# A 64-row matmul made 128 rows deep with zeros: the query products of a split-precision cross-attention

## The chip, the cores and the metric

The kernel runs on one core of one Trainium2 chip. The metric is the time of one execution on the device in microseconds. A kernel is timed several times on the same chip, and the median is given.

## The reference

A decoder layer in float32 on `x` of 16 batches x 256 tokens x 512 channels: causal self-attention, then cross-attention to a context of 256 tokens per batch, then a mixture of experts, each on a layer-normed input and added to `x`. The change touches cross-attention alone:

```python
kv_c = kv @ W_kvc                 # 128 channels
q_c = q @ W_dq                    # 192 channels (QC)
q_nope = (q_c @ W_uq).reshape(b, lq, H, HD)      # 16 heads x 128
q_rope = rope((q_c @ W_qr).reshape(b, lq, H, R)) # 16 heads x 64
k_nope = (kv_c @ W_uk).reshape(b, lk, H, HD)
v      = (kv_c @ W_uv).reshape(b, lk, H, HD)
k_rope = rope(kv_c @ W_kr)
scores = (q_nope . k_nope + q_rope . k_rope) / sqrt(HD + R)
scores = where(seg - 8 <= key <= seg, scores, -1e30)
out    = softmax(scores) @ v, heads joined, @ W_o
```

The query latent `q_c` has 192 channels, which is one and a half times the 128 rows that a matmul can contract.

## The kernel before

The three parts run one after the other, each as a block with its own instruction streams for PE, ScalarE (ACT), VectorE (DVE), GpSimd (POOL) and SyncE, which meet only by semaphores. The order on each engine is written out by hand.

*Split precision.* Every float32 operand is kept as two tiles, `_hi` (rounded by a copy on ACT) and `_lo` (the rest, by a subtraction on DVE or POOL). A product is three matmuls in the same bank: hi x hi, hi x lo, lo x hi (the helper `product`, lines 93 to 95).

*Folded weights.* `W_uq` and `W_uk` are multiplied once ahead of the loop into `wa`, and `W_uv` with `W_o` into `wvo`, so a head's query product goes straight from the 192-channel latent to the key's 128-channel latent. `wr` holds `W_qr`, each column twice.

*The second chunk of 192.* Channels 0 to 127 are chunk 0 of the tiles. Channels 128 to 191 are chunk 1, and the kernel stores them twice. `wdq` has these 64 columns twice, so `qc_hi[:, 1, :]` holds the same 64 channels in rows 0 to 63 and again in rows 64 to 127, and so does `qc_lo`. The weights' chunk 1 is stacked: rows 0 to 63 are the high part, rows 64 to 127 the low part (`stacked`, line 622, and `chunks`, line 668). One 128-row matmul of this chunk with `qc_hi` (line 1188) thus makes hi x hi and lo x hi together. What is left, the weights' high part with `qc_lo`, is a matmul of 64 rows (line 1189). It is the only 64-row matmul of the loop.

*One query product* (`query`, line 1182) is so ten matmuls of 256 columns: for the rotary bank `b_qr_ps` and then for the plain bank `b_qa_ps`, lines 93, 94, 95, 1188, 1189. The last one's semaphore releases DVE's `rotated` (line 983, rotary) or ACT's copy (line 882, plain).

*The loop.* A hardware loop of 16 iterations, one batch each, over 16 heads; a "unit" is one head of one batch. In a unit PE runs `scores(h + 1)` (12 matmuls), `probs_t(h)` (4 transposes, line 1212), `query(h + 2)`, `projected(h - 1)` (6 matmuls of 512 columns into `b_o_ps`) and `mixed(h)` (6 matmuls into `b_z_ps`). Unit 0 has no `projected`. After unit 13 the end of the batch is written out: the next batch's layer norm is transposed, its latents are made, the last heads are finished, and `query` runs for heads 0 and 1 of the next batch, with the rotated keys of that batch between (`rotated_keys`, lines 966 to 976; `scores` waits for `kr_lo`).

*The chain beside PE.* `scores(h + 1)` is masked on DVE (line 995), its exponentials are taken on ACT (line 888), then ACT copies the rotary query to `b_qr_hi` (line 880), POOL subtracts for `b_qr_lo` (line 1111), and the next `scores` waits for it (`qr_lo`). DVE normalises the probabilities (line 1006) before their transposes. At the end of a batch DVE adds the result to the residual (line 1073), in its queue ahead of the next batch's `masked(1)`.

Of the kernel before, what the change touches and what calls it, by code (L numbers as in the profile page):

```python
# [6 lines left out]
F32 = mybir.dt.float32  # L7
# [4 lines left out]
ALU = mybir.AluOpType  # L12
# [3 lines left out]
P = 128  # L16
B, S, D = 16, 256, 512
# [73 lines left out]
def product(pe, out, lhs, rhs, first, last):  # L91

    pe.matmul(out, lhs[0], rhs[0], start=first, stop=False)  # L93
    pe.matmul(out, lhs[0], rhs[1], start=False, stop=False)  # L94
    return pe.matmul(out, lhs[1], rhs[0], start=False, stop=last)  # L95
# [506 lines left out]
def cross_attention(nc, x1, ctx_t, seg_cols, w_kvc, w_dq, uq_t, w_qr, uk_t, kr_uv, uv_t, w_o, trig, rot_cs, key_ids,  # L602
# [8 lines left out]
    with ExitStack() as outer:  # L611
# [8 lines left out]
        QT = QC - P  # L620
# [24 lines left out]
        with ExitStack() as ctx:  # L645
# [75 lines left out]
            @block.scalar  # L721
            def _(act):
                act.wait_ge(plain_in, 96)
                for raw, _, hi, _, _ in plain:
                    act.activation(hi, raw, ACT.Copy).then_inc(plain_hi, 1)
                for n, (bank, _, hi, _, _) in enumerate(folded):
                    act.wait_ge(fold_mm, n + 1)
                    act.activation(hi, bank, ACT.Copy).then_inc(fold_hi, 1)

            @block.vector  # L730
            def _(v):
                v.wait_ge(plain_in, 96)
                for n, (raw, rows, _, hi, lo) in enumerate(plain):
                    v.wait_ge(plain_hi, n + 1)
                    v.tensor_tensor(lo, raw[rows], hi.bitcast(F32), ALU.subtract)
                for n, (bank, rows, _, hi, lo) in enumerate(folded):
                    v.wait_ge(fold_hi, n + 1)
                    v.tensor_tensor(lo, bank[rows], hi.bitcast(F32), ALU.subtract).then_inc(fold_lo, 1)
# [25 lines left out]
        with ExitStack() as ctx:  # L764
# [5 lines left out]
            def pb(name, shape):  # L770
                return ctx.enter_context(nc.psum_tensor("b_" + name, shape, F32))
# [5 lines left out]
            def parts(name, shape):  # L777
                return sb(name + "_hi", shape, F32R), sb(name + "_lo", shape, F32R)
# [6 lines left out]
            xt, ct, qc = parts("xt", [P, DC, S]), parts("ct", [P, DC, S]), parts("qc", [P, QCC, S])  # L785
# [11 lines left out]
            qa_ps, qr_ps, s_ps, t_ps, z_ps, x_ps = (pb(n, [P, 512]) for n in ("qa_ps", "qr_ps", "s_ps", "t_ps", "z_ps",  # L797
                                                                              "x_ps"))
# [139 lines left out]
            def _(v):  # L938
                for s in (qa_lo, qr_rot, s_masked, p_inv, p_norm, pt_lo, z_lo, out_ready, ln_chain):
                    v.sem_inc(s, SEED)  # L940
                v.tensor_copy(segf[:], segi[:]).then_inc(seg_float, 1)
                v.wait_ge(seg_float, 1)
                v.tensor_scalar(segmid[:], segf[:], -float(LOOKBACK // 2), None, ALU.add).then_inc(seg_ready, 1)
# [15 lines left out]

                def query_latent(batch):  # L960
                    v.wait_ge(qc_hi, batch.done(1, 1))
                    v.tensor_tensor(qc[1][:].rearrange("p c t -> p (c t)"), qr_ps[:],
                                    qc[0][:].rearrange("p c t -> p (c t)").bitcast(F32),
                                    ALU.subtract).then_inc(qc_lo, 1)

                def rotated_keys(batch):
# [55 lines left out]
                norm_t(first, 1)  # L1022
                latent(first)
                query_latent(first)
                rotated_keys(first)
                rotated_keys_lo(first)
# [8 lines left out]
                with v.Fori(0, B) as i:  # L1035
# [18 lines left out]
                    norm_t(nxt, 1)  # L1054
                    normalize(unit, H - 1)
                    query_latent(nxt)
                    mixed(unit, H - 2)
                    probs_t(unit, H - 1)
# [74 lines left out]
            def _(pe):  # L1133
# [48 lines left out]
                def query(unit, h, head):  # L1182
                    for bank, free, w, done in ((qr_ps, qr_rot, wr, qr_mm), (qa_ps, qa_lo, wa, qa_mm)):
                        pe.wait_ge(free, unit.done(h - 1))
                        cols = slice(head * L, (head + 1) * L)
                        product(pe, bank[:, 0:S], (w[0][:, 0, cols], w[1][:, cols]), [a[:, 0, :] for a in qc], True,
                                False)
                        pe.matmul(bank[:, 0:S], w[0][:, 1, cols], qc[0][:, 1, :], start=False, stop=False)
                        pe.matmul(bank[:, 0:S], w[0][0:QT, 1, cols], qc[1][0:QT, 1, :], start=False,  # L1189
                                  stop=True).then_inc(done, 1)  # L1190

                def scores(unit, h):
# [42 lines left out]
                rotated_keys(first)  # L1235
                pe.wait_ge(qc_lo, 1)
                query(unit, 0, 0)
                query(unit, 1, 1)
                pe.wait_ge(kr_lo, 1)
                scores(unit, 0)  # L1240
                latent_rows(first)
                with pe.Fori(0, B) as i:
                    val = Values(pe, i)
                    unit, now, nxt = Unit(val), Batch(val, 0), Batch(val, 1)
                    for h in range(H - 2):
                        scores(unit, h + 1)
                        probs_t(unit, h)
                        query(unit, h + 2, h + 2)
                        if h == 0:
                            pe.wait_ge(kn_ready, now.done(1, 1))  # L1250
                        if h == 1:
                            pe.wait_ge(out_ready, now.done(1, SEED))
                        if h >= 1:
                            projected(unit, h - 1)
                        mixed(unit, h)
# [858 lines left out]
```

## Time and profile before

| what | value |
|---|---|
| time, median of 3 runs | 3506.41 us (3506.02 to 3506.43) |
| the profiled execution's own time, by its span from the first to the last instruction | 3562.6 us |
| PE busy | 3317.8 us (93%), 22252 matmuls |
| DVE busy | 2145.5 us (60%) |
| ACT busy | 1587.4 us (45%) |
| POOL busy | 561.0 us (16%) |
| mean granted TensorE clock | 0.956 of full |

Cross-attention's loop takes from about 1335 to 2960 us of the span. Matmuls are pipelined: a matmul's record is longer than its share of the array, so the records overlap, and the cost of one in a stream is read from start to start. PEld is the load of the stationary operand. "Idle before" in square brackets names what ended the engine's wait.

### The profile page before, as it was taken

The numbers are of one execution on the slowest core, as the hardware profiler recorded it, in microseconds if no ns is written. First come the engines' busy times: TensorE is split into PE (matmuls) and PEld (weight loads), VectorE is DVE, ScalarE is ACT, GpSimd is POOL, SyncE is SP. The second block draws the span as 40 slices with busy tenths as digits, with TensorE's granted clock in tenths as the row PEclk, the third lists the DMA queues.
The fourth block names the chain that finished last, engine by engine and source line by source line (L and its number), as shares of the span: only waits on it lengthen the run. The fifth ranks groups of instructions, "written<-read, shape, count | busy, mean of one in ns | idle before, by whom it ended". The sixth has DMA issues, their size and how long they took to land. (4 is left out here: it accounts for less than half of the span.)

```text
span 3562.6 us, 64803 instructions
## 1 busy us (share of the span) xinstructions
PE 3317.8 (93%) x22252; PEld 2987.1 (84%) x22252; DVE 2145.5 (60%) x7091; ACT 1587.4 (45%) x4443; POOL 561.0 (16%) x606
## 2 busy tenths in 40 slices
PE   5999999999999959999999999999999996892598
PEld 5999999999999948888888888888888886882597
DVE  5666666666666646666666666666666665572232
ACT  4554445545444534444444444444444443440244
POOL 1000000000000012211111222111112220005156
PEclk9999999999999979999999999999999996696799
DMA  3000000000000040000000000000000005112266
GB/s 121 18 18 24 29 18 18 18 18 35 18 18 18 18 157 1 24 24 24 24 24 11 12 24 24 24 24 24 24 12 12 24 24 195 38 50 82 92 162 152
DMA packets 86431, 148.77 MB, mean 42 GB/s; under 512 B 9934, under 2 KB 23630, under 8 KB 85888
## 3 DMA queue, kind: packets, MB, share of 16 engines
q1 hardware_dynamic: 76240, 131.46, 10.5%
q0 software_dynamic: 10160, 16.93, 2.2%
q8 instruction: 15, 0.25, 0.0%
q14 instruction: 16, 0.13, 0.0%
HBM read 96.96 MB, written 60.70 MB: 44 GB/s over the span
## 5 line engine op out<-in xcount | busy, mean ns | idle before, releaser
L1111 POOL TENSOR_TENSOR b_qr_lo<-b_tq,b_qr_hi 128x256 fp32r<-128x256 f32 x258 | 191.3, 742 | 1268.3 <-ACT b_qr_hi L880 1268.3
L995 DVE CUSTOM_DVE_ANT_0 b_pr<-b_s_ps,b_mask 128x256 f32<-128x256 f32 x514 | 197.8, 422 | 200.5 <-PE b_s_ps L95 200.4
L894 ACT ACTIVATE b_pt_hi<-b_t_ps 128x512 fp32r<-128x512 f32 x256 | 153.5, 599 | 317.5 <-PE b_t_ps L1212 316.6
L898 ACT ACTIVATE b_z_hi<-b_z_ps 128x256 fp32r<-128x256 f32 x256 | 98.4, 384 | 412.7 <-PE b_z_ps L95 411.1
L888 ACT ACTIVATE b_pr<-b_pr,b_top 128x256 f32<-128x256 f32 x514 | 257.1, 502 | 3.6 <-DVE b_top L995 3.4
L320 ACT ACTIVATE a_pr<-a_pr,a_top 128x128 f32<-128x128 f32 x257 | 103.4, 402 | 290.7 <-DVE a_top L406 290.7
L93 PE MATMUL b_o_ps<-b_wvo_hi,b_z_hi 128*128 128x512 f32 x512 | 227.5, 444 | 0.0
L486 POOL TENSOR_TENSOR a_res<-a_res,a_bp 128x512 f32<-128x512 f32 x32 | 40.8, 1299 | 1113.0 <-DMA a_res<-in_x 1113.0
L1006 DVE TENSOR_SCALAR b_pr<-b_pr,b_rinv 128x256 f32<-128x256 f32 x514 | 204.1, 438 | 9.1
L95 PE MATMUL a_o_ps<-a_wp_hi,a_y_lo 128*128 128x512 f32 x512 | 202.7, 396 | 0.0
L95 PE MATMUL b_o_ps<-b_wvo_hi,b_z_lo 128*128 128x512 f32 x512 | 201.7, 394 | 0.0
L94 PE MATMUL a_o_ps<-a_wp_lo,a_y_hi 128*128 128x512 f32 x512 | 201.5, 394 | 0.0
L93 PE MATMUL a_o_ps<-a_wp_hi,a_y_hi 128*128 128x512 f32 x512 | 201.5, 394 | 0.0
L94 PE MATMUL b_o_ps<-b_wvo_lo,b_z_hi 128*128 128x512 f32 x512 | 201.0, 393 | 0.0
L1017 DVE TENSOR_TENSOR b_z_lo<-b_z_ps,b_z_hi 128x256 fp32r<-128x256 f32 x256 | 108.5, 424 | 126.5 <-ACT b_z_hi L898 126.5
L93 PE MATMUL a_s_ps<-a_kt_hi,a_q_hi 128*128 128x128 f32 (+1 forms) x514 | 164.3, 320 | 15.2 <-DVE a_wp_lo L249 15.2
L987 DVE TENSOR_TENSOR b_q_lo<-b_qa_ps,b_q_hi 128x256 fp32r<-128x256 f32 x258 | 109.3, 424 | 112.0 <-ACT b_q_hi L882 112.0
L1011 DVE TENSOR_TENSOR b_pt_lo<-b_t_ps,b_pt_hi 128x512 fp32r<-128x512 f32 x256 | 174.3, 681 | 1.9
L93 PE MATMUL a_q_ps<-a_xt_hi,a_wd_hi 128*128 128x256 f32 x516 | 153.0, 297 | 2.9 <-issue 2.9
L1212 PE MATMUL b_t_ps<-b_ident,b_pr 128*128 128x128 f32 x1024 | 153.4, 272 | 0.1
L983 DVE TENSOR_TENSOR b_tq<-b_qr_ps,b_qtrig 128x256 f32<-128x256 f32 x258 | 109.4, 424 | 68.9 <-PE b_qr_ps L1189 68.7
L93 PE MATMUL a_x_ps<-a_xt_hi,a_wd_hi 128*128 128x256 f32 x516 | 150.8, 292 | 0.0
(364 smaller groups left out, 11803.6 us busy)
## 6 DMA issues: line engine op xcount, KB each, us to landing
e_xin<-xg SPq DMA_DIRECT2D x8, 1300.0 KB, 9.5
xg<-s_zeros SPq DMA_DIRECT2D x7, 1300.0 KB, 16.0
a_xin<-in_x SPq DMA_DIRECT2D x17, 512.0 KB, 3.3
b_xin<-x SPq DMA_DIRECT2D x17, 512.0 KB, 3.6
b_ctr<-in_ctx_t SPq DMA_DIRECT2D x17, 512.0 KB, 4.8
a_res<-in_x SPq DMA_DIRECT2D x16, 512.0 KB, 4.1
x<-a_res SPq DMA_DIRECT2D x16, 512.0 KB, 2.7
b_res<-x SPq DMA_DIRECT2D x16, 512.0 KB, 5.5
```

The costliest lines, as they stand in the source:

```text
L93: pe.matmul(out, lhs[0], rhs[0], start=first, stop=False)
L94: pe.matmul(out, lhs[0], rhs[1], start=False, stop=False)
L95: return pe.matmul(out, lhs[1], rhs[0], start=False, stop=last)
L888: last = act.activation(pr[n][:, t, :], pr[n][:, t, :], ACT.Exp, bias=top[n][:, t:t + 1], scale=-1.0, accum_out=rsum[n][:, t:t + 1])
L894: act.activation(pt[0][:].rearrange("p k t -> p (k t)"), t_ps[:], ACT.Copy).then_inc(pt_hi, 1)
L983: v.tensor_tensor(tq[h % 2][:], qr_ps[:, 0:S], qtrig[:], ALU.mult).then_inc(qr_rot, 1)
L987: v.tensor_tensor(q[h % 2][1][:], qa_ps[:, 0:S], q[h % 2][0][:].bitcast(F32), ALU.subtract).then_inc(qa_lo, 1)
L995: last = v.tensor_tensor_reduce(out=pr[n][:, t, :], in0=s_ps[:, t * S:(t + 1) * S], in1=mask[:, t, :], scale=-scale, scalar=3e38, op0=ALU.add,
L1006: last = v.tensor_scalar(pr[n][:, t, :], pr[n][:, t, :], rinv[n][:, t:t + 1], None, ALU.mult)
L1011: v.tensor_tensor(pt[1][:].rearrange("p k t -> p (k t)"), t_ps[:], pt[0][:].rearrange("p k t -> p (k t)").bitcast(F32), ALU.subtract).then ...
L1111: g.tensor_tensor(qr[h % 2][1][:], tq[h % 2][:], qr[h % 2][0][:].bitcast(F32), ALU.subtract).then_inc(qr_lo, 1)
L1212: last = pe.transpose(t_ps[:, at:at + P], pr[n][:, t, k * P:(k + 1) * P], ident[:])
```

## The change

The 64-row matmul becomes one of 128 rows. Its stationary operand is then the same full tile as line 1188's (high part over low part). Rows 64 to 127 of the moving tile `qc_lo`, chunk 1, are set to zero once ahead of the loop, so that the weights' low part adds nothing. To keep them zero, DVE's subtraction of `query_latent`, one instruction of 128 x 512 before, is written as two: 128 x 256 for chunk 0, and 64 x 256 for rows 0 to 63 of chunk 1. It runs once a batch. No other instruction is changed or moved.

```diff
--- before.py
+++ after.py
@@ -938,6 +938,7 @@
             def _(v):
                 for s in (qa_lo, qr_rot, s_masked, p_inv, p_norm, pt_lo, z_lo, out_ready, ln_chain):
                     v.sem_inc(s, SEED)
+                v.memset(qc[1][QT:P, 1, :].bitcast(F32), 0.0)
                 v.tensor_copy(segf[:], segi[:]).then_inc(seg_float, 1)
                 v.wait_ge(seg_float, 1)
                 v.tensor_scalar(segmid[:], segf[:], -float(LOOKBACK // 2), None, ALU.add).then_inc(seg_ready, 1)
@@ -959,8 +960,8 @@
 
                 def query_latent(batch):
                     v.wait_ge(qc_hi, batch.done(1, 1))
-                    v.tensor_tensor(qc[1][:].rearrange("p c t -> p (c t)"), qr_ps[:],
-                                    qc[0][:].rearrange("p c t -> p (c t)").bitcast(F32),
+                    v.tensor_tensor(qc[1][:, 0, :], qr_ps[:, 0:S], qc[0][:, 0, :].bitcast(F32), ALU.subtract)
+                    v.tensor_tensor(qc[1][0:QT, 1, :], qr_ps[0:QT, S:2 * S], qc[0][0:QT, 1, :].bitcast(F32),
                                     ALU.subtract).then_inc(qc_lo, 1)
 
                 def rotated_keys(batch):
@@ -1186,7 +1187,7 @@
                         product(pe, bank[:, 0:S], (w[0][:, 0, cols], w[1][:, cols]), [a[:, 0, :] for a in qc], True,
                                 False)
                         pe.matmul(bank[:, 0:S], w[0][:, 1, cols], qc[0][:, 1, :], start=False, stop=False)
-                        pe.matmul(bank[:, 0:S], w[0][0:QT, 1, cols], qc[1][0:QT, 1, :], start=False,
+                        pe.matmul(bank[:, 0:S], w[0][:, 1, cols], qc[1][:, 1, :], start=False,
                                   stop=True).then_inc(done, 1)
 
                 def scores(unit, h):
```

## Rows read from the trace of the kernel before

**Rows 1.** Busy time by stretch, the loop of cross-attention (stretch, length, then engine busy and count).
```profile
1335.00:2960.00 1625.00, 1620.88 (x10562) 1416.35 (x10562) 1049.25 (x3287) 731.00 (x2172) 325.07 (x431) 1.00 0.06 19
```
**Rows 2.** Waits of PE's matmuls in 1330 to 2960 us (total, times, longest).
```profile
PE b_z_ps L93 <- DVE b_pt_lo L1011: 3.6, 16, 0.2
```
**Rows 3.** Lines L1188 and L1189, rotary bank (ns min/median/max, first and last start).
```profile
L1188 PEld LDWEIGHTS b_qr_ps<-b_qc_hi,b_wr_hi x258: 188/193/252, 1331.3 to 2965.5; 128*128 128x128 f32 x129
L1188 PE MATMUL b_qr_ps<-b_qc_hi,b_wr_hi x258: 276/276/415, 1331.4 to 2965.6; 128*128 128x256 f32 x129
```
**Rows 4.** The same view of line L1189.
```profile
L1189 PEld LDWEIGHTS b_qr_ps<-b_qc_lo,b_wr_hi x258: 182/183/286, 1331.6 to 2965.9; 64*128 64x128 f32 x129
L1189 PE MATMUL b_qr_ps<-b_qc_lo,b_wr_hi x258: 379/382/580, 1331.6 to 2965.9; 64*128 64x256 f32 x129
```
**Rows 5.** Timeline of one ordinary unit, PE and PEld (start us, us, engine, what).
```profile
2005.61 0.36 PE L93 MATMUL b_qr_ps<-b_qc_hi,b_wr_hi 128*128 128x256 f32 x1
...
2005.81 0.28 PE L94 MATMUL b_qr_ps<-b_qc_lo,b_wr_hi 128*128 128x256 f32 x1
...
2006.05 0.28 PE L1188 MATMUL b_qr_ps<-b_qc_hi,b_wr_hi 128*128 128x256 f32 x1
...
2006.26 0.38 PE L1189 MATMUL b_qr_ps<-b_qc_lo,b_wr_hi 64*128 64x256 f32 x1
...
2006.57 0.38 PE L93 MATMUL b_qa_ps<-b_qc_hi,b_wa_hi 128*128 128x256 f32 x1
2006.68 0.19 PEld L94 LDWEIGHTS b_qa_ps<-b_qc_lo,b_wa_hi 128*128 128x128 f32 x1
...
2006.79 0.28 PE L94 MATMUL b_qa_ps<-b_qc_lo,b_wa_hi 128*128 128x256 f32 x1
...
2007.55 0.50 PE L93 MATMUL b_o_ps<-b_wvo_hi,b_z_hi 128*128 128x512 f32 x1
...
2007.88 0.39 PE L94 MATMUL b_o_ps<-b_wvo_lo,b_z_hi 128*128 128x512 f32 x1
...
2008.11 0.40 PE L95 MATMUL b_o_ps<-b_wvo_hi,b_z_lo 128*128 128x512 f32 x1
...
2009.63 0.28 PE L95 MATMUL b_z_ps<-b_pt_hi,b_kn_lo 128*128 128x256 f32 x1
...
2009.75 0.28 PE L93 MATMUL b_s_ps<-b_kt_hi,b_q_hi 128*128 128x256 f32 x1
...
2011.54 0.36 PE L93 MATMUL b_qr_ps<-b_qc_hi,b_wr_hi 128*128 128x256 f32 x1
```
**Rows 6.** Timeline of the same unit, the other engines.
```profile
2005.61 0.43 DVE L995 CUSTOM_DVE_ANT_0 b_pr<-b_s_ps,b_mask 128x256 f32<-128x256 f32 x1 [0.68 <-PE b_s_ps L95]
...
2007.42 0.40 ACT L880 ACTIVATE b_qr_hi<-b_tq 128x256 fp32r<-128x256 f32 x1
...
2007.90 0.74 POOL L1111 TENSOR_TENSOR b_qr_lo<-b_tq,b_qr_hi 128x256 fp32r<-128x256 f32 x1 [1.74 <-ACT b_qr_hi L880]
...
2008.66 1.09 DVE L1006 TENSOR_SCALAR b_pr<-b_pr,b_rinv 128x256 f32<-128x256 f32 x2
```
**Rows 7.** Timeline where one batch meets the next.
```profile
1434.13 0.42 DVE L983 TENSOR_TENSOR b_tq<-b_qr_ps,b_qtrig 128x256 f32<-128x256 f32 x1 [0.18 <-PE b_qr_ps L1189]
...
1436.59 0.42 DVE L975 TENSOR_TENSOR b_kr_lo<-b_pr,b_kr_hi 128x256 fp32r<-128x256 f32 x1
...
1437.25 0.36 PE L93 MATMUL b_s_ps<-b_kt_hi,b_q_hi 128*128 128x256 f32 x1
```
**Rows 8.** Timeline, the next batch's first unit.
```profile
1442.85 1.28 DVE L1073 TENSOR_TENSOR b_res<-b_o_ps,b_res 128x512 f32<-128x512 f32 x2
...
1444.33 0.42 DVE L995 CUSTOM_DVE_ANT_0 b_pr<-b_s_ps,b_mask 128x256 f32<-128x256 f32 x1 [0.20 <-PE b_s_ps L95]
...
1446.62 0.74 POOL L1111 TENSOR_TENSOR b_qr_lo<-b_tq,b_qr_hi 128x256 fp32r<-128x256 f32 x1 [5.15 <-ACT b_qr_hi L880]
...
1447.51 0.36 PE L93 MATMUL b_s_ps<-b_kt_hi,b_q_hi 128*128 128x256 f32 x1
```

## The prediction, made before the changed kernel ran

> **What bounds the kernel now.** I read the busy time by stretch first. In cross-attention's loop PE is busy for 1620.88 of 1625 us at the full granted clock (1.00, the 2.4 GHz level), DVE for 1049 us, ACT for 731 us [rows 1]. PE bounds this part. Then PE's waits: over the loop there is only one that comes back, that of `mixed` for `b_pt_lo` in each batch's unit 0, 16 times and 3.6 us in all [rows 2]. So nothing but PE's own stream sets the pace, and what the stream is made of has to be read from start to start, since the records overlap.
>
> The two lines of the change come next. L1188 (128 rows) and L1189 (64 rows) both stream 256 columns, 258 times for each bank. The 64-row record is the longer: 382 ns against 276 ns [rows 3, 4]. That is not yet a cost, for a record is longer than its share of the array. The timeline of one unit shows the cost [rows 5]. An ordinary 256-column matmul follows the one before it after 0.12 us, also where the bank and the operands change: the last of `b_z_ps` at 2009.63, the first of `b_s_ps` at 2009.75. Round the 64-row one it is otherwise. From L1188 to L1189 it takes 0.21 us (2006.05 to 2006.26), from there to the next bank's L93 0.31 us (2006.57), and from that one to L94 0.22 us (2006.79). That is 0.74 us for three steps that cost 0.36 us elsewhere.
>
> **What the change removes.** I check this over the whole query product. From its L94 at 2005.81 to `projected`'s L94 at 2007.88 is 2.07 us [rows 5]. It is nine steps of 256 columns and one of 512. At the ordinary 0.12 us and 0.23 us (2007.88 to 2008.11) they would take 9 x 0.12 + 0.23 = 1.31 us. So a query product carries 0.76 us of hesitation, 0.38 us for each of its two 64-row matmuls. Repeated weights are not the cause: L93 and L94 share their stationary tile too and stand 0.12 us apart in ordinary places. Nor is the semaphore at the end of a group, since the last of `b_z_ps` has one as well. What is left is the row count, which goes up to 128 with the change. I therefore cost the new L1189 as an ordinary matmul: its load may grow from 183 to 193 ns, as L1188's [rows 3, 4], and such loads lie beside the matmul before.
>
> The Trainium skill, TensorE: Matmul & The Clock Gate, section on packing small matmuls, says that a weight load overlaps matmuls in flight only when its row group differs. By that a full 128-row load could not overlap at all, the deeper matmul would gain nothing, and the change would be worth 0. The trace disagrees: the load for L94 starts at 2006.68, 0.11 us into the 0.38 us record of L93, with all 128 rows in both [rows 5]. The Trainium skill, TensorEngine Tiling (Array Packing), section Tiling Modes, says that a change of tiling mode drains the engine. Were it a full drain, each 64-row matmul would cost (0.28 - 0.12) + (0.38 - 0.12) = 0.42 us by the records, or 217 us for 516 of them. The rows give 0.38, and I stay with them.
>
> The gross sum: a batch issues 16 query products, 256 in the loop and 2 ahead of it. 258 x 0.76 = 196 us.
>
> **What of it stays on the path.** An ordinary unit (units 1 to 13, which issue 13 query products) lasts from 2005.61 to 2011.54, 5.93 us [rows 5]. After the change PE alone would need 5.93 - 0.76 = 5.17 us. Is another chain longer than that? The chain is `masked` on DVE, the exponentials and `b_qr_hi` on ACT, `b_qr_lo` on POOL, the next `scores`. In this unit `masked` starts at 2005.61, ACT's copy at 2007.42 (it is behind the exponentials, so it doesn't come sooner when the rotary bank is ready sooner), and POOL ends at 2007.90 + 0.74 = 2008.64 [rows 6]. PE can start 0.15 us behind POOL's end: in unit 0 POOL ends at 1446.62 + 0.74 = 1447.36 and `scores` starts at 1447.51 [rows 8]. So the earliest start here is 2008.79. `scores` starts at 2009.75 now and would at 2008.99: 0.20 us of cover is left. The normalised probabilities end at 2008.66 + 1.09 = 2009.75 [rows 6], and their transposes would begin at about 2010.4, twelve steps behind that start. DVE idles 0.68 us before `masked` [rows 6], so an occasional layer norm piece fits. Units 1 to 13 keep the full 0.76 us: 13 x 0.76 = 9.9 us a batch.
>
> Unit 0 keeps nothing. It has no `projected`, and there `scores` already starts 0.15 us behind POOL [rows 8]: its period is the chain's own. Its 0.76 us is lost.
>
> Where the batches meet two products remain, heads 0 and 1 of the next batch. `scores` of head 0 starts at 1437.25, 0.24 us behind the end of `b_kr_lo` (1436.59 + 0.42) [rows 7]; it waits for the rotated keys. These stand in DVE's queue behind `rotated`, which itself waits for the rotary L1189 and starts at 1434.13. An ordinary L1189 would start 0.09 us earlier and its record be 0.10 us shorter, so this chain moves up by 0.19 us, not by 0.76. The second product is then cut in full, but DVE's residual sum stands in the queue ahead of `masked(1)`: it ends at 1442.85 + 1.28 = 1444.13, and `masked` starts at 1444.33 [rows 8]. That is 0.20 us of room, plus what the sum itself moves up: at least the 0.19 us, and some more because ACT's exponentials ahead of it stand behind the copy of the plain query, which also comes sooner. The bounds are 0.20 us (the sum doesn't move) and 0.95 us (0.19 + 0.76, it isn't in the way); I take 0.55 us for both products together, nearer to the lower, where the rows stand.
>
> A batch thus gains 9.9 + 0.55 = 10.4 us, and 16 batches 167 us.
>
> **What it adds.** The memset is one short DVE instruction ahead of the loop, hidden behind the load of constants and PE's start: 0. The split subtraction costs at most one more 128 x 256 one a batch, 0.42 us by its like at 1434.13 [rows 7]. The one wait that comes back in the loop is for another tile [rows 2]; for `b_qc_lo` PE doesn't wait there, because the end of `mixed`, four transposes and the rotated keys' matmuls lie before. I take 0; were the cover gone it would be 16 x 0.42 = 7 us. The two products ahead of the loop I take at 0 as well (0 to 1.5 us saved).
>
> The profiled execution would go from 3562.6 us to 3396 us. It was 56 us longer than the median of the runs; cross-attention ran at full clock in it, so I take the saving over as it is: 3506.4 - 167 = 3339 us.
>
> **The rivals.**
> - *Chain (22%).* The 0.20 us of cover is thin. If the chain takes 0.35 us longer at the new pace, because ACT's or POOL's work meets other neighbours, each ordinary unit gives back 0.15 us: 13 x 16 x 0.15 = 31 us, so 3370 us. For it: unit 0 shows the chain as the bound. Against: the order on ACT and DVE doesn't change, and each step is timed from the one before.
> - *Part of the hesitation stays (8%).* The 0.10 us between L93 and L94 also appears behind the transposes (2005.61 to 2005.81) [rows 5]. If it belonged to each new product, 2 x 0.10 x 208 = 42 us would stay: 3381 us. Against: `b_z_ps` to `b_s_ps` has no such step.
> - *Nothing is late (7%).* All 196 us come through: 3310 us.
> - *Slower (3%).* The hesitation belongs to the place in the product and not to the row count, and the loads are on the path. Then nothing is removed, 516 loads grow by 10 ns (5 us), and the split subtraction adds up to 7 us: 3506 to 3518 us, 3514 taken. It decides if the new L1189 still stands 0.21 us behind L1188.
> - The forecast keeps 60%.
>
> **How the numbers follow.** The likeliest case is 3339 us. Its own range is 3325 to 3350 us, from the bounds of the batches' meeting (-16 x 0.35, +16 x 0.4), the subtraction and the reading of 0.01 us steps. With the chain, the partial case and most of the gross one the range is 3308 to 3388 us. A difference of 0.2% (7 us) is what a measurement of this kernel can tell from none. Faster is all but the last rival, held a little lower for what I don't see: 0.95; within 0.2% 0.03; slower 0.02, both from the last rival and its like.
>
> **What will show it.** L1189 with 128 rows, a record of about 280 ns, 0.12 us behind L1188; the next L93 0.12 us behind it; L94 after that at 0.12 us, but still 0.20 us behind the transposes. An ordinary unit of 5.17 us, unit 0 as long as now. PE gets small waits for `b_qr_lo` and `b_kr_lo`, and DVE's idle before `masked` shrinks. Wrong would be: steps of 0.2 and 0.3 us that stay (the row count wasn't it), or ordinary steps with units of 5.3 us and PE waits for POOL in all of them (the chain).

## The result and the profile after

The changed kernel takes 3336.18 us (median of 4 runs, 3328.25 to 3336.97) against 3506.22 us before (median of 4). The ratio on record is 0.9505, 95% interval 0.9491 to 0.9519 (the two medians divide to 0.9515): 5% faster, 170 us.

The page's row of the engines, the busy time of cross-attention's loop, and PE's waits there (columns as in rows 1 and 2):

```profile
PE 3102.9 (93%) x22252; PEld 2908.0 (87%) x22252; DVE 2132.9 (64%) x7109; ACT 1585.6 (48%) x4443; POOL 559.5 (17%) x606
```

```profile
1335.00:2785.00 1450.00, 1424.57 (x10569) 1352.35 (x10567) 1038.17 (x3307) 731.21 (x2173) 323.88 (x431) 1.00 0.06 22
```

```profile
PE b_z_ps L93 <- DVE b_pt_lo L1012: 11.5, 16, 0.7
PE b_s_ps L93 <- DVE b_kr_lo L976: 7.7, 16, 0.5
PE b_s_ps L93 <- POOL b_qr_lo L1112: 5.5, 15, 0.4
```

PE makes as many matmuls as before, but its records add up to 215 us less than in the table above. The loop still is PE's: 1425 of 1450 us, at a granted clock of 1.00 as before. Three waits now come back with the batches. The one for `b_pt_lo` grew from 3.6 us [rows 2] to 11.5 us, and those for `b_kr_lo` (7.7 us) and `b_qr_lo` (5.5 us) are new.

The changed line, which is L1190 in this kernel (one line was added), in the view of rows 3 and 4:

```profile
L1190 PEld LDWEIGHTS b_qr_ps<-b_qc_lo,b_wr_hi x258: 187/191/193, 1330.1 to 2787.5; 128*128 128x128 f32 x129
L1190 PE MATMUL b_qr_ps<-b_qc_lo,b_wr_hi x258: 280/283/284, 1330.3 to 2787.6; 128*128 128x256 f32 x129
```

The load grew by 8 ns (183 to 191, median), the matmul's record shrank from 382 to 283 ns. Its surroundings on the timeline of PE, in a product that doesn't follow transposes, where the batches meet:

```profile
1425.39 0.28 PE L95 MATMUL b_qr_ps<-b_qc_hi,b_wr_lo 128*128 128x256 f32 x1
1425.51 0.28 PE L1189 MATMUL b_qr_ps<-b_qc_hi,b_wr_hi 128*128 128x256 f32 x1
1425.63 0.28 PE L1190 MATMUL b_qr_ps<-b_qc_lo,b_wr_hi 128*128 128x256 f32 x1
1425.75 0.28 PE L93 MATMUL b_qa_ps<-b_qc_hi,b_wa_hi 128*128 128x256 f32 x1
1425.87 0.28 PE L94 MATMUL b_qa_ps<-b_qc_lo,b_wa_hi 128*128 128x256 f32 x1
...
1426.23 0.28 PE L1190 MATMUL b_qa_ps<-b_qc_lo,b_wa_hi 128*128 128x256 f32 x1
1426.35 0.39 PE L93 MATMUL b_o_ps<-b_wvo_hi,b_z_hi 128*128 128x512 f32 x1
1426.57 0.39 PE L94 MATMUL b_o_ps<-b_wvo_lo,b_z_hi 128*128 128x512 f32 x1
```

The steps that were 0.21, 0.31 and 0.22 us [rows 5] are all 0.12 us, and the first 512-column matmul keeps its successor 0.22 us away in place of 0.33 us. It is the same in the ordinary units, where only the first step of a product, the one behind the transposes, stays at 0.20 us.

Where the batches meet, PE now waits 0.49 us for the rotated keys, which it met almost in step before [rows 7]:

```profile
1422.98 0.43 DVE L976 TENSOR_TENSOR b_kr_lo<-b_pr,b_kr_hi 128x256 fp32r<-128x256 f32 x1 [0.15 <-ACT b_kr_hi L869]
...
1423.64 0.35 PE L93 MATMUL b_s_ps<-b_kt_hi,b_q_hi 128*128 128x256 f32 x1 [0.49 <-DVE b_kr_lo L976]
```

The starts of the first `scores` matmul of each unit give the loop's periods. They are means over the batches of one profile, without the first, in us; "meeting" is the stretch from `scores(15)` to `scores` of the next head 0, and then from there to head 1. A batch has eleven ordinary units (2 to 12), and "last" is the stretch from `scores(14)` to `scores(15)`, which has the next batch's layer norm in it:

| | meeting | unit 0 | unit 1 | ordinary unit | last | a batch | loop |
|---|---|---|---|---|---|---|---|
| before | 12.53 + 5.21 | 5.04 | 5.99 | 5.93 | 7.80 | 101.77 | 1627.5 |
| after | 12.34 + 4.44 | 5.35 | 5.21 | 5.13 | 6.99 | 90.80 | 1451.7 |

The loop is 175.8 us shorter. The profiled spans differ by more, 3562.6 - 3326.4 = 236 us, and that has nothing to do with the change. In the profiled execution of before PE waited once for 64.3 us in the mixture stage behind the loop. This is its row among PE's waits there, and below it the same row of an experiment told further down (the 64-row matmul on the lower rows), whose loop is as long as before's (1627.0 us) and whose span is 3507.3 us:

```profile
PE s_ps_x L1694 <- DVE s_xt_lo L1535: 69.5, 2, 64.3
```

```profile
PE s_ps_x L1694 <- DVE s_xt_lo L1535: 5.2, 1, 5.2
```

So the profile of before had one stall that its timed runs can't have had, for its span stood 56 us above them. What the loop gives (176 us) and the medians show (170 us) still differ by 6 us. The stages outside the loop spread by about as much from run to run (the changed kernel's runs in all three groups go from 3326.5 to 3339.6 us, while its loop is 1451.7 or 1451.8 us in all three profiles), so I can't say more of these 6 us. In the two later groups of runs told below the medians of before and of the changed kernel differ by 168 and 175 us.

### The profile page after: what moved, and what is told of

The parts are those of the page before. It is cut to its first block and busy times, and to the rows that moved or that the text cites. A ratio compares the mean times of both kernels' runs of the same rounds, so it can differ in the third digit from the quotient of the medians.

```text
span 3326.4 us, 64821 instructions
## 1 busy us (share of the span) xinstructions
PE 3102.9 (93%) x22252; PEld 2908.0 (87%) x22252; DVE 2132.9 (64%) x7109; ACT 1585.6 (48%) x4443; POOL 559.5 (17%) x606
## 5 line engine op out<-in xcount | busy, mean ns | idle before, releaser
L996 DVE CUSTOM_DVE_ANT_0 b_pr<-b_s_ps,b_mask 128x256 f32<-128x256 f32 x514 | 197.7, 422 | 157.0 <-PE b_s_ps L95 150.6
L93 PE MATMUL b_o_ps<-b_wvo_hi,b_z_hi 128*128 128x512 f32 x512 | 200.3, 391 | 0.0
L93 PE MATMUL b_s_ps<-b_kt_hi,b_q_hi 128*128 128x256 f32 x514 | 148.4, 289 | 14.1 <-DVE b_kr_lo L976 7.7
L93 PE MATMUL b_z_ps<-b_pt_hi,b_kn_hi 128*128 128x256 f32 x512 | 146.1, 285 | 11.5 <-DVE b_pt_lo L1012 11.5
```

Of the source, the lines that this page charges most:

```text
L996: last = v.tensor_tensor_reduce(out=pr[n][:, t, :], in0=s_ps[:, t * S:(t + 1) * S], in1=mask[:, t, :], scale=-scale, scalar=3e38, op0=ALU.add,
```

## The experiments

The diffs are shortened: words such as "rotary bank" stand for longer code. An "ordinary unit" is one of units 2 to 12, as in the table.

**Is it the 64 rows, and what of them?** First the old work in another order: the two 64-row matmuls of a product next to each other.

```diff
 product(rotary bank, chunk 0, first); matmul(rotary bank, 128 rows)
 matmul(rotary bank, 64 rows, last)
-product(plain bank, chunk 0, first); matmul(plain bank, 128 rows)
-matmul(plain bank, 64 rows, last)
+matmul(plain bank, 64 rows, first)
+product(plain bank, chunk 0); matmul(plain bank, 128 rows, last)
```

> The kernel before, with the two 64-row matmuls of a query product put next to each other: the rotary bank's stays last in its group, the plain bank's becomes first in its group. Same work. Theory 'switch' (the hesitation is paid on going from 128 rows to 64 and back): one excursion in place of two, steps of 0.21, 0.12, 0.31 and 0.22 us, an ordinary unit of 5.93 - 0.38 = 5.55 us, in all 16 x 13 x 0.38 = 79 us and up to 10 us where batches meet, so 3415 to 3427 us. Rival 'each matmul' (every 64-row matmul pays 0.38 us wherever it stands): an ordinary unit of 5.93 us and 3506 us.

Measured: 3424.28 us, ratio to before 0.9759 (0.9735 to 0.9784); ordinary unit 5.54 us. Its timeline, with the weight loads (PEld), L1191 and L1186 being the 128-row and the 64-row matmul:

```profile
1503.56 0.28 PE L1191 MATMUL b_qr_ps<-b_qc_hi,b_wr_hi 128*128 128x256 f32 x1
1503.77 0.18 PEld L1186 LDWEIGHTS b_qr_ps<-b_qc_lo,b_wr_hi 64*128 64x128 f32 x1
1503.77 0.38 PE L1186 MATMUL b_qr_ps<-b_qc_lo,b_wr_hi 64*128 64x256 f32 x1
...
1503.88 0.19 PEld L1186 LDWEIGHTS b_qa_ps<-b_qc_lo,b_wa_hi 64*128 64x128 f32 x1
...
1503.99 0.28 PE L1186 MATMUL b_qa_ps<-b_qc_lo,b_wa_hi 64*128 64x256 f32 x1
...
1504.20 0.19 PEld L93 LDWEIGHTS b_qa_ps<-b_qc_hi,b_wa_hi 128*128 128x128 f32 x1
1504.20 0.38 PE L93 MATMUL b_qa_ps<-b_qc_hi,b_wa_hi 128*128 128x256 f32 x1
...
1504.42 0.28 PE L94 MATMUL b_qa_ps<-b_qc_lo,b_wa_hi 128*128 128x256 f32 x1
```

The switch decides, not the number of 64-row matmuls. The steps are 0.21, 0.22, 0.21 and 0.22 us (means over 176 units 0.206, 0.223, 0.208 and 0.223), so one of my step sizes was off: between the two 64-row matmuls I expected 0.12 us and after them 0.31 us. The rows show what the 0.38 us is made of. An ordinary load starts 0.11 us ahead of its matmul, beside the matmul before. At a switch, load and matmul start together (1503.77 both, 1504.20 both): the load didn't run ahead. That costs 0.09 us. The step behind it is again longer by 0.10 us. My reading is that a matmul which carried its own load hides the next load less; the rows fit it, but nothing here shows it by itself. One switch costs 0.19 us in two pieces. In the kernel before two switches followed each other at once, and the pieces fell on three steps: 0.09, 0.10 + 0.09, 0.10.

**Half of the change.** The rotary bank's last matmul has 128 rows, the plain bank's 64.

```diff
-matmul(bank, w[0][:, 1, cols], qc[1][:, 1, :])
+deep = slice(0, 128 if rotary else 64)
+matmul(bank, w[0][deep, 1, cols], qc[1][deep, 1, :])
```

> Half of the change: the rotary bank's last matmul has 128 rows, the plain bank's still 64. Same result. Additive theory: one hesitation of 0.38 us is left in each product, an ordinary unit of 5.13 + 0.39 = 5.52 us, about half of the saving, 3418 to 3426 us. Rival: the hesitation is one per product and the second would cost it alone (then near 3506 us) or the first alone (then near 3336 us).

Measured: 3415.73 us, ratio 0.9736 (0.9719 to 0.9752); ordinary unit 5.54 us, the meeting 12.34 + 4.83 us. The time is 2 us under the range that I gave, within the spread of its runs, and the unit is where it was expected: the two hesitations add up. The rotary half alone brings the whole 0.18 us of the first stretch of the meeting, as the chain of the rotated keys has only the rotary product in it; the adjacent order, whose rotary product ends as late as before, leaves that stretch at 12.53 us.

**How deep must it be?** 96 rows, of which 32 meet zeros.

```diff
-matmul(bank, w[0][:, 1, cols], qc[1][:, 1, :])
+matmul(bank, w[0][0:96, 1, cols], qc[1][0:96, 1, :])
```

> The changed kernel, but the last matmul contracts 96 rows, of which rows 64 to 95 are zero in the moving tile. Same result. Theory 'half array' (only 64 rows or fewer are another mode): steps of 0.12 us as with 128 rows, 3336 us within 3 us. Rival 'any partial depth': steps of 0.2 and 0.3 us and about 3506 us.

Measured: 3338.22 us, ratio 0.9516 (0.9498 to 0.9535); ordinary unit 5.15 us, all steps of the product behind its first 0.11 to 0.13 us. 96 rows go with 128.

**Does it matter which 64 rows?**

```diff
-matmul(bank, w[0][0:64, 1, cols], qc[1][0:64, 1, :])
+matmul(bank, w[0][64:128, 1, cols], qc[1][64:128, 1, :])
```

> The kernel before, but the 64-row matmul takes rows 64 to 127 of both tiles in place of rows 0 to 63. It leaves out high weights x low latent of channels 128 to 191 (it multiplies their low weights instead). Theory 'switch': the same steps of 0.21, 0.31 and 0.22 us, unit 5.93 us, 3506 us. Rival: it is the place of the rows that costs, and the steps change by more than 0.05 us.

Measured in one run: 3509.06 us beside 3506.61 us for before; unit 5.93 us, the steps 0.21, 0.31 and 0.22 us again. The place of the rows doesn't matter.

**Are the zeros needed?** No memset, and the subtraction in one instruction again.

```diff
-v.memset(qc[1][QT:P, 1, :], 0.0)
-v.tensor_tensor(qc[1][:, 0, :], ...); v.tensor_tensor(qc[1][0:QT, 1, :], ...)
+v.tensor_tensor(qc[1][:], qr_ps[:], qc[0][:], ALU.subtract)
```

> 128 rows as in the changed kernel, but without the memset and with the subtraction in one instruction of 128 x 512, so rows 64 to 127 hold the latent's low part a second time and low weights x low latent are added (a more exact product). Theory: depth alone counts, not zeros, and the split subtraction is hidden: within 2 us of the changed kernel, the same steps. Rival 1: the subtraction's 0.07 to 0.42 us is on the path where batches meet, 1 to 7 us faster. Rival 2: zeros make the matmul cheaper, then slower.

The changed kernel was run beside it.

> The changed kernel once more, as the base of this group: 3328 to 3337 us.

Measured: 3333.94 us without zeros, ratio 0.9512 (0.9497 to 0.9526), and 3336.42 us with them, 0.9516 (0.9503 to 0.9529). They can't be told apart by time. The loops are 1450.8 and 1451.8 us in the two profiles, so the zeros and the split cost about 1 us in all. It isn't the subtraction's own time. In the changed kernel DVE starts `masked` late in units 4 and 11 of every batch (by 0.36 us in the first batch, by 0.11 us in the later ones), and in the kernel without zeros it doesn't; why is open. Since the low part of the weights times the low part of the latent may well be added, the zeros weren't needed.

**Is the chain the next bound of an ordinary unit?** Two matmuls fewer in each product.

```diff
-product(pe, bank, (w[0], w[1]), (qc_hi, qc_lo), True, False)
+pe.matmul(bank, w[0], qc_hi, start=True, stop=False)
+pe.matmul(bank, w[0], qc_lo, start=False, stop=False)
```

> The changed kernel without the two matmuls of low weights x high latent for channels 0 to 127 (that term is left out): eight matmuls in a query product in place of ten, 0.24 us less of PE's work in a unit. If the chain over DVE, ACT and POOL bounds at 4.97 to 5.02 us, an ordinary unit goes from 5.13 to that, with PE waiting for b_qr_lo in every unit, and the kernel gains about 16 x 13 x 0.14 = 29 us. If only PE bounds, the unit is 4.89 us and the gain 50 us. Unit 0 stays at 5.34 us by both.

Measured: 3317.28 us, ratio 0.9463 (0.9448 to 0.9477), 19 us under the changed kernel of its group; ordinary unit 5.03 to 5.05 us, two of eleven at 5.15 us. One unit on the timeline:

```profile
1460.77 0.42 DVE L996 CUSTOM_DVE_ANT_0 b_pr<-b_s_ps,b_mask 128x256 f32<-128x256 f32 x1 [0.31 <-PE b_s_ps L95]
...
1463.07 0.75 POOL L1112 TENSOR_TENSOR b_qr_lo<-b_tq,b_qr_hi 128x256 fp32r<-128x256 f32 x1 [3.00 <-ACT b_qr_hi L880]
...
1463.96 0.36 PE L93 MATMUL b_s_ps<-b_kt_hi,b_q_hi 128*128 128x256 f32 x1
...
1464.15 0.28 PE L94 MATMUL b_s_ps<-b_kt_lo,b_q_hi 128*128 128x256 f32 x1
...
1465.82 0.42 DVE L996 CUSTOM_DVE_ANT_0 b_pr<-b_s_ps,b_mask 128x256 f32<-128x256 f32 x1 [0.32 <-PE b_s_ps L95]
```

The chain bounds, as supposed, but at 5.05 us, not at 4.97 to 5.02 us, and the gain is 19 us, not 29 us. From `masked` to POOL's end is 3.05 us, and `scores` starts 0.14 us later. What I had missed comes next: when PE has waited, its first step is 0.19 us and not 0.12 us (1463.96 to 1464.15), so `scores` itself gets longer as soon as it is late, and the next `masked` starts 1.86 us after it. Unit 0 didn't stay at 5.35 us either; it took 5.42 us.

**What holds unit 0?** DVE takes the first half of the residual ahead of head 0's normalisation, behind a semaphore of its own on the first output bank. It builds on the kernel without zeros.

```diff
-normalize(unit, H)
 v.wait_ge(res_in, ...)
-v.wait_ge(o_mm, unit.done(H - 1))
-for t in range(ST): v.tensor_tensor(res[t], o_ps[t], res[t], ALU.add)
+v.wait_ge(o_half, ...); v.tensor_tensor(res[0], o_ps[0], res[0], ALU.add)
+normalize(unit, H)
+v.wait_ge(o_mm, ...); v.tensor_tensor(res[1], o_ps[1], res[1], ALU.add)
```

> The kernel without zeros, and in addition DVE adds the first half of the residual before it normalises head 0, in the time in which it idles for ACT (its own semaphore on the first output bank), the second half after it. Same work. Theory: in the changed kernel the residual sum keeps masked(1) 0.3 us late, and unit 0 is bound by the chain that starts there; unit 0 goes from 5.34 to about 5.05 us and the kernel gains 16 x 0.3 = 5 us. Rival: unit 0 is bound by the transposes' copy on ACT or by the normalised probabilities, which come 0.1 to 0.4 us later; then no gain, or up to 3 us slower.

> The kernel of the split residual once more, as the base of this group: the loop of cross-attention 4 us shorter than without the split (1446.7 us in its profile), the time about 5 us under the changed kernel's if the mixture stage's own spread allows to see it.

> The changed kernel once more, beside the other two of this group: 3328 to 3340 us, its loop 1451.7 us as in its two profiles so far.

Measured: 3331.69 us, ratio 0.9498 (0.9485 to 0.9511) in the first group, 3329.68 us, 0.9495 (0.9482 to 0.9508) in the second, where the changed kernel took 3332.39 us, 0.9501 (0.9488 to 0.9514). The times don't separate the two kernels, but the profiles do: unit 0 goes from 5.35 to 5.04 us, and the loop from 1450.8 to 1446.7 and 1446.3 us. First unit 0 of the changed kernel, then of this one; DVE's residual sum is L1074 there, L1072 and L1075 here, and L996 is `masked(1)`:

```profile
1429.07 1.28 DVE L1074 TENSOR_TENSOR b_res<-b_o_ps,b_res 128x512 f32<-128x512 f32 x2
...
1430.26 0.41 DVE L996 CUSTOM_DVE_ANT_0 b_pr<-b_s_ps,b_mask 128x256 f32<-128x256 f32 x1
...
1432.11 0.36 PE L93 MATMUL b_z_ps<-b_pt_hi,b_kn_hi 128*128 128x256 f32 x1 [0.73 <-DVE b_pt_lo L1012]
...
1432.54 0.74 POOL L1112 TENSOR_TENSOR b_qr_lo<-b_tq,b_qr_hi 128x256 fp32r<-128x256 f32 x1 [4.67 <-ACT b_qr_hi L880]
...
1433.42 0.36 PE L93 MATMUL b_s_ps<-b_kt_hi,b_q_hi 128*128 128x256 f32 x1 [0.37 <-POOL b_qr_lo L1112]
```

```profile
1428.88 0.68 DVE L1072 TENSOR_TENSOR b_res<-b_o_ps,b_res 128x512 f32<-128x512 f32 x1
...
1430.25 0.68 DVE L1075 TENSOR_TENSOR b_res<-b_o_ps,b_res 128x512 f32<-128x512 f32 x1
...
1431.13 0.42 DVE L996 CUSTOM_DVE_ANT_0 b_pr<-b_s_ps,b_mask 128x256 f32<-128x256 f32 x1 [0.19 <-PE b_s_ps L95]
...
1434.30 0.36 PE L93 MATMUL b_s_ps<-b_kt_hi,b_q_hi 128*128 128x256 f32 x1 [0.17 <-POOL b_qr_lo L1112]
```

In the changed kernel `masked(1)` starts behind the residual sum with no idle time of its own; in this one it waits for PE (1431.13, 0.19 us idle), and all that follows is earlier. Counted from `scores(1)`, which starts at 1428.08 and at 1429.26 us in the two profiles, `masked` starts 2.18 us behind it in the one and 1.87 us behind it in the other. The difference is the 0.31 us that unit 0 lost.

**Is the meeting held by the rotated keys?** In addition DVE's queue is put in another order.

```diff
 mixed(unit, H - 2)
-probs_t(unit, H - 1)
-rotated(unit, H)
-rotated_keys(nxt)
+rotated_keys' two products; rotated(unit, H); rotated_keys' sum
+probs_t(unit, H - 1)
 query(unit, H)
```

> The kernel of the split residual, and in addition DVE's queue where the batches meet is put in another order: the rotated keys' two products first, then the rotary query, then the keys' sum, and only then the subtraction for the last head's transposed probabilities. Same work. Theory: scores of head 0 waits for b_kr_lo there (0.48 us, 16 times); with its chain about 0.7 us earlier, and the transposed probabilities 0.25 us late for PE, the stretch from scores(15) to scores(16) goes from 12.34 to about 12.0 us, 16 x 0.35 = 5.6 us. Rival: b_qr_lo or b_q_lo is late next, or PE loses as much before mixed; then the stretch stays within 0.1 us of 12.34.

Measured: 3311.39 us, ratio 0.944 (0.9425 to 0.9455); beside it the split residual alone took 3329.68 us. The meeting goes from 12.34 + 4.44 to 11.70 + 4.35 us, twice what I expected of it, and the loop from 1446.3 to 1435.1 us. The rest of the 18 us lies outside the loop, where one kernel's runs spread by about 10 us. In PE's waits that for `b_kr_lo` is gone:

```profile
PE b_z_ps L93 <- DVE b_pt_lo L1013: 9.8, 16, 0.6
PE b_s_ps L93 <- POOL b_qr_lo L1112: 2.8, 16, 0.2
```

The step from the last matmul of `b_z_ps` to `scores` goes from 0.76 to 0.11 us. That is the 0.64 us of the first stretch: the whole wait is saved, because `b_pt_lo` wasn't late for PE there either. The first step within `scores` goes from 0.19 to 0.12 us, which is most of what the second stretch gains. The keys' sum is cheaper here than where it stood. First it in the changed kernel (L972), ahead of the loop and then in the loop with POOL beside it; then in this one (L973):

```profile
1330.32 0.43 DVE L972 TENSOR_TENSOR b_pr<-b_pr 128x256 f32<-128x256 f32 x1
...
1421.47 0.74 POOL L1112 TENSOR_TENSOR b_qr_lo<-b_tq,b_qr_hi 128x256 fp32r<-128x256 f32 x1 [12.38 <-ACT b_qr_hi L880]
...
1421.63 0.85 DVE L972 TENSOR_TENSOR b_pr<-b_pr 128x256 f32<-128x256 f32 x1
```

```profile
1421.20 0.41 DVE L973 TENSOR_TENSOR b_pr<-b_pr 128x256 f32<-128x256 f32 x1
...
1421.81 0.74 POOL L1112 TENSOR_TENSOR b_qr_lo<-b_tq,b_qr_hi 128x256 fp32r<-128x256 f32 x1 [12.43 <-ACT b_qr_hi L881]
...
1422.46 0.41 DVE L977 TENSOR_TENSOR b_kr_lo<-b_pr,b_kr_hi 128x256 fp32r<-128x256 f32 x1
...
1423.27 0.28 PE L93 MATMUL b_s_ps<-b_kt_hi,b_q_hi 128*128 128x256 f32 x1
```

The sum takes 0.85 us where POOL works at the same time, and 0.41 to 0.43 us where it doesn't. The first row is the same line of the same kernel behind the same two products in DVE's queue, so the order of the queue isn't what doubles it. This kernel has the lowest median of the study.

## Why the prediction was right, and where it was off

The prediction was 3339 us, with 3325 to 3350 us for its likeliest case; 3336 us came.

*The bound.* PE's stream set the pace, before and after. Right.

*The hesitation and its cause.* The steps of 0.2 and 0.3 us went to 0.12 us with the row count, and the experiments speak against the other causes that I named: which rows are used (lower rows), zeros (no zeros) and a stationary tile shared with the matmul before (96 rows, which loads another shape than its predecessor) don't matter, and two 64-row matmuls side by side pay as one. The Trainium skill, TensorE: Matmul & The Clock Gate, section on packing small matmuls, has loads overlap only across row groups; the 128-row load of [rows 5] doesn't follow that, and with such loads alone the changed kernel keeps its 0.12 us steps. The Trainium skill, TensorEngine Tiling (Array Packing), section Tiling Modes, has a change of mode drain the engine; the experiments show a price of the change of mode, 0.19 us each way, and less than the 0.42 us for both that a full drain made by the records.

*The size.* I took 0.76 us for a product. Averaged over the ordinary units the steps round the two 64-row matmuls lost 0.765 us, and yet the unit lost 0.79 us (5.927 to 5.133). The missing 0.03 us lies in the other 32 steps, which changed by -7 to +7 ns and are 1 ns shorter on average; the one behind the third matmul of the rotary bank went from 0.125 to 0.118 us. Against the 0.76 us of the sum the 13 products of units 1 to 13 so gave some 7 us more over the kernel. Why the other steps are shorter stays open.

*The cover of the chain.* I found 0.20 us, counted at the start of `scores`. The changed kernel has nearly that. In its ordinary units `scores` starts 0.32 us behind POOL's end (the last two rows below), and where PE waits for POOL 0.15 us, so 0.17 us is left of a unit that is 0.03 us shorter than I took. Two units are the exception, 4 and 11 of the first batch: `masked` starts 2.14 us behind `scores` in place of 1.78 us, `scores` of the next head stands 0.15 us behind POOL (the first three rows), and the unit takes 5.31 us. There the chain did bind, for 0.4 us over the kernel.

```profile
1359.72 0.43 DVE L996 CUSTOM_DVE_ANT_0 b_pr<-b_s_ps,b_mask 128x256 f32<-128x256 f32 x1 [1.09 <-PE b_s_ps L95]
...
1362.01 0.73 POOL L1112 TENSOR_TENSOR b_qr_lo<-b_tq,b_qr_hi 128x256 fp32r<-128x256 f32 x1 [4.18 <-ACT b_qr_hi L880]
...
1362.89 0.35 PE L93 MATMUL b_s_ps<-b_kt_hi,b_q_hi 128*128 128x256 f32 x1
...
1372.17 0.74 POOL L1112 TENSOR_TENSOR b_qr_lo<-b_tq,b_qr_hi 128x256 fp32r<-128x256 f32 x1 [3.09 <-ACT b_qr_hi L880]
...
1373.23 0.28 PE L93 MATMUL b_s_ps<-b_kt_hi,b_q_hi 128*128 128x256 f32 x1
```

What I had left out is that `scores` itself grows by 0.08 us once PE has waited. As a period the cover is therefore only 0.09 us (5.13 against 5.05 us with eight matmuls); this changed nothing of note here.

*Unit 0.* "As long as now" was wrong: it took 5.35 us for 5.04. The term was in the sum in another place. I had let DVE's residual sum hold back part of what the meeting gains, and that part appears as a longer unit 0. Together the meeting and unit 0 gained 0.182 + 0.775 - 0.305 = 0.65 us a batch, against the 0.55 us that I took between bounds of 0.20 and 0.95 us. The meeting alone gained the upper bound, and unit 0 gave 0.31 us of it back. The 0.19 us for the rotated keys was measured as 0.18 us.

*What it adds.* Memset and split subtraction: about 1 us against the 0 taken, most of it in the late `masked` of units 4 and 11.

*The sum.* A batch gained 10.97 us in place of 10.4. The loop so gained 176 us for 167, and the medians 170 us. By the loop alone the time would have been 3331 us. That the forecast is within 3 us of the time is so in part luck: it owes something to the 6 us by which loop and medians differ.

*The rivals.* The chain didn't bind but for the two units above, no part of the hesitation stayed (the step behind the transposes is 0.20 us before and after), and not everything came through: 258 x 0.79 = 205 us would have been the full amount. The loop gave 176 us, and most of the other 29 us went into the three waits and the slow steps behind them.

## What to carry to other kernels

In a stream of matmuls read the steps from start to start and not the records: where one step differs from its like, look at what differs in shape on both sides of it. A 64-row matmul between full ones could here be made full with zeros, or with data that may be added, at a cost of about 1 us in all; if it must stay short, put the short ones next to each other, since here the switch was paid and not the matmul. When a saving on the bounding engine is large, walk the chain beside it in the special places of the loop first (the first unit, the place where batches meet): what is left to gain there was worth 16 us of the loop here, by two changes in the order of DVE's queue.

## What the runs showed of the hardware that I had not expected

- A switch between 64 and 128 rows cost 0.19 us at full granted clock: the load doesn't run ahead (0.09 us) and the next step is long (0.10 us). 96 rows behaved as 128 (5.15 against 5.13 us for an ordinary unit).
- A long first step also stands at two other places of PE's stream: 0.19 us in place of 0.12 us behind a wait (1463.96 to 1464.15 above), and 0.20 us behind the transposes [rows 5].
- DVE's sum of two SBUF tiles of 128 x 256 takes 0.85 us beside POOL's subtraction (all 16 times in the changed kernel's loop) and 0.41 to 0.43 us without it, in another place of the queue and in the same place ahead of the loop. No run changes POOL's work alone, so POOL as the cause fits all rows but wasn't isolated further.
